# Square roots of the norms: one power on GpSimd per tile in place of a Newton chain on VectorE

## The chip, the core and the metric

The kernel runs on one core of a Trainium2 chip. The core's engines run side by side and meet through semaphores: TensorE (matmuls, which write to PSUM banks), VectorE and GpSimd (elementwise work), ScalarE (activation functions), and SyncE, which issues the DMAs. GpSimd can't read PSUM. The metric is the device time of one execution in microseconds (us); lower is better.

## What is computed

A block of attention with random features and a gated feed-forward network (FFN), on x of 4 batches, 2048 tokens, 512 channels. What the change touches is the norm of each head's query and key row:

```python
def _feature_map(x, rf):
    proj = jnp.einsum('bhnd,fd->bhnf', x, rf) / jnp.sqrt(jnp.float32(NUM_FEATURES))
    norm = jnp.linalg.norm(x, axis=-1, keepdims=True)
    return jnp.exp(proj - norm)
...
q_prime = _feature_map(q, random_features)
k_prime = _feature_map(k, random_features)
kv = jnp.einsum('bhnf,bhnd->bhfd', k_prime, v)
normalizer = jnp.einsum('bhnf,bhf->bhn', q_prime, k_prime.sum(axis=2))
out = jnp.einsum('bhnf,bhfd->bhnd', q_prime, kv) / (normalizer[..., None] + 1e-06)
...
x = x + (out @ w_out.T + b_out) * silu(ffn(xn))     # xn: x with LayerNorm
```

There are 16 heads of 32 channels, so a token has 16 key norms and 16 query norms.

## The kernel before

Tokens are worked on in tiles of 512 (`TOK`), four to a batch, as 128 partitions by four groups of tokens. For each of the four batches three stages follow one another: four **k tiles** (keys and values are projected, the keys' features summed with the values into `kvs`), four **q tiles** (query features, attention, output projection), four **FFN tiles**. The k tiles of the first batch also prepare the FFN's weights ("set-up"); the first k tile of the later batches also finishes the FFN rows of the batch before; the last k tile of each batch also projects the queries of the first q tile.

Each engine has a program written out by hand, and runs it in order. An instruction that waits for a semaphore holds up all that stands behind it on its engine. The norms go through these steps, once for each k tile and each q tile, so 32 times:

- ScalarE copies a projected group and squares it into `sqL` (`split_high`, activations at the helper's line L686); VectorE makes the low half of the copy (`split_low`, L1139) and so frees the PSUM bank; GpSimd rounds the square to 16 bit (`square_high`, L921), and VectorE makes its rest (`square_low`, L1145).
- TensorE sums the squares of each head into the PSUM tile `small` (`square_sums`); VectorE copies the 128x64 sums out (`sums_out`, L1150) into `ssb`.
- `roots` on VectorE: a bit trick on the integers as a first guess of 1/sqrt, three Newton rounds of three instructions, and a last product with `ssb`: 12 instructions on 128x64 elements (L1160 to L1175), each waiting for the one before, the result in `rsb`.
- In a k tile VectorE then copies the third group of values (`v_out`, L1180), makes `nk` out of `rsb` (L1479), copies the fourth group, and subtracts `nk` from the keys' features (`k_minus_norm`, L1186), which ScalarE puts through exp. TensorE can't make the next features before the subtraction has read the bank.
- In a q tile VectorE writes the norms as two 16-bit halves (`norm_rows`, L1209 and L1212), TensorE transposes them (`norms_T`, L462), VectorE copies them out (`norms_out`, L1218), and TensorE adds them to the query features (`minus_norms`). In q tiles 1 and 2 of the code (the norms of q tiles 2 and 3) VectorE's `out_rows` (L1237), which frees the bank of an output projection, stands right behind `norm_rows`.

GpSimd otherwise splits the normalised x of the next tile in two halves (`split_x`, L912 and L914), four times a k tile, for TensorE's transposes (L378), multiplies and adds the last rows of the FFN (`finish`, L929 and L934), and already takes two small powers, on 128x4 elements: `rsqrt_x` (L906), `ffn_root` (L938). In the last k tile each `split_x` is followed by one `square_high` of the first q tile, which needs ScalarE's square.

In what follows "q tile 0" is the first q tile of a batch; the norms of q tile t are made during q tile t-1, and those of q tile 0 at its own start. "bank" is a PSUM bank; "arena" holds several buffers of the stages.

Of the kernel before, what the change touches and what calls it, by code (L numbers as in the profile page):

```python
# [85 lines left out]
def build_program(nc, x, w_qkv, w_out, b_out, rf, w_fc, ln_w, ln_b, w_proj, c_ident, c_sel, c_heads, c_pick, out):  # L86
# [4 lines left out]
    with ExitStack() as ctx:  # L91
# [3 lines left out]
        def sem(name):  # L95
            return ctx.enter_context(nc.semaphore(name))
# [65 lines left out]
        ssb = sb("ssb", [P, SUB * HEADS], F32)  # L162
        rsb = sb("rsb", [P, SUB * HEADS], F32)
        nk = sb("nk", [P, SUB * HEADS], F32)
        rt_y = sb("rt_y", [P, SUB * HEADS], F32)
        rt_t = sb("rt_t", [P, SUB * HEADS], F32)
        mhalf = sb("mhalf", [P, SUB], F32)
        bst = sb("bst", [P, SUB, 6], F32)
        mv = sb("mv", [P, SUB, 2], F32)
# [60 lines left out]

        p_full, p_free = sem("p_full"), sem("p_free")
        a_hi, a_sq, g_sqh, v_sql = sem("a_hi"), sem("a_sq"), sem("g_sqh"), sem("v_sql")
        pe_ssq, v_ssb, v_rt1, v_root, v_nk = sem("pe_ssq"), sem("v_ssb"), sem("v_rt1"), sem("v_root"), sem("v_nk")

        f_full, f_free, a_kp = sem("f_full"), sem("f_free"), sem("a_kp")
        pe_kv, v_kva = sem("pe_kv"), sem("v_kva")
# [27 lines left out]
        PU, FU = 64, 64  # L264
        PI, WI = (32, 36, 40, 48), (44, 52, 56, 60)

        ROOT_STEPS = 11

        def kp_column(h):

# [622 lines left out]
        @block.gpsimd  # L893
        def _(pool):
            g = nc.gpsimd


            g.memset(mhalf[:, :], -0.5)
            g.memset(ones32[:, :], 1.0)
            g.memset(rfb[:, :, :], 0.0)  # L900
            g.memset(nrm[:, :, :], 0.0)
            g.memset(ones16[:, :], 1.0).then_inc(g_const, 1)

            def rsqrt_x(m):
                pool.wait_ge(ln_ve, m + 1)
                g.tensor_tensor(rstd[:, :], ve[:, :], mhalf[:, :], ALU.pow).then_inc(ln_rstd, 1)  # L906

            def split_x(m, s):
                pool.wait_ge(pe_t, 4 * m + s + 1)
                pool.wait_ge(ln_xn, 4 * m + s + 1)  # L910
                settle(pool, g_own)
                g.tensor_scalar(xhl[:, s % 2, 0, :], xln[:, s, :], 1.0, 0.0, ALU.mult, ALU.add).then_inc(ln_hi, 1)  # L912
                pool.wait_ge(ln_hi, 4 * m + s + 1)
                g.tensor_tensor(xhl[:, s % 2, 1, :], xln[:, s, :], xhl[:, s % 2, 0, :],  # L914
                                ALU.subtract).then_inc(ln_lo, 1)

            def square_high(h4, r, gg):
                pool.wait_ge(pe_ssq, r)
                pool.wait_ge(a_sq, h4 + gg + 1)
                settle(pool, g_own)  # L920
                g.tensor_scalar(sqh[:, gg, :], sqL[:, gg % 2, :], 1.0 / SQ_LIFT, 0.0, ALU.mult,  # L921
                                ALU.add).then_inc(g_sqh, 1)

            def finish(e):

                pool.wait_ge(v_u, e + 1 + 1)
                settle(pool, g_own)
                y = yb[:, ds(e % 4, 1), :].rearrange("p a d -> p (a d)")
                g.tensor_tensor(y, y, S[:, ds((e % 16) * D, D)], ALU.mult).then_inc(g_us, 1)  # L929
                pool.wait_ge(xr_in, 16 * e + 16 + 1)  # L930
                pool.wait_ge(g_us, e + 1)
                settle(pool, g_own)
                xr = xres[:, ds(e % 2, 1), :].rearrange("p a d -> p (a d)")
                g.tensor_tensor(y, y, xr, ALU.add).then_inc(g_o, 1)  # L934

            def ffn_root(n):
                pool.wait_ge(v_s5, n + 1)
                g.tensor_tensor(frs[:, :], fv[:, :], mhalf[:, :], ALU.pow).then_inc(g_rs, 1)  # L938

            def ffn_tile(n):  # L940
                ffn_root(n - 1)
                with pool.Fori(0, SUB) as q:
                    finish(4 * n - 4 + q)

            pool.wait_ge(g_const, 1)
            rsqrt_x(0)
            for s in range(SUB):
                if s == SUB - 1:
                    pool.wait_ge(v_max, 6)
                    g.partition_all_reduce(gm[:, :], mx[:, :], P, ABSMAX).then_inc(g_max, 1)  # L950
                split_x(0, s)

            def kv_tile(b, t, n, after_ffn=False, setup=None, first_q=False):
                h4, r = 32 * b + 4 * t, 8 * b + t
                rsqrt_x(n + 1)
                if after_ffn:
                    ffn_root(n - 1)
                    pool.wait_ge(pe_st, n + 1)
                    settle(pool, g_own)
                for gg in range(KD):  # L960
                    square_high(h4, r, gg)
                for s in range(SUB):
                    split_x(n + 1, s)
                    if first_q:
                        square_high(h4 + 4, r + 1, s)
                    if after_ffn and s:
                        finish(4 * n - 4 + s - 1)
                if after_ffn:
                    finish(4 * n - 1)

            def row(b, last):
                n0 = snap(pool, b * TB)
                n3 = snap(pool, b * TB + TB - 1)
                for t in range(1, TB):
                    for gg in range(KD):
                        square_high(32 * b + 16 + 4 * t, 8 * b + 4 + t, gg)
                with pool.Fori(1, TB) as t:
                    ffn_tile(snap(pool, b * TB + t))
                if last:
                    ffn_root(n3)  # L980
                    for q in range(SUB - 1):
                        finish(16 * b + 12 + q)

                    e = 16 * b + 15
                    pool.wait_ge(v_us, 1)
                    pool.wait_ge(xr_in, 16 * e + 16 + 1)
                    g.tensor_tensor(yb[:, SUB - 1, :], yb[:, SUB - 1, :], xres[:, e % 2, :], ALU.add).then_inc(g_o, 1)
                else:
                    kv_tile(snap(pool, b + 1), 0, snap(pool, n0 + TB), after_ffn=True)
                    with pool.Fori(1, TB - 1) as t:  # L990
                        kv_tile(snap(pool, b + 1), t, snap(pool, n0 + TB + t))
                    kv_tile(snap(pool, b + 1), TB - 1, snap(pool, n0 + 2 * TB - 1), first_q=True)

            for t in range(TB):
                kv_tile(0, t, t, setup=t, first_q=t == TB - 1)
            pool.wait_ge(v_tern, 8)
            with pool.Fori(0, B - 1) as b:
                row(b, False)
            row(B - 1, True)
# [3 lines left out]
        def _(dve):  # L1003
# [145 lines left out]
                dve.wait_ge(pe_ssq, r + 1)  # L1149
                v.tensor_scalar(ssb[:, :], small[:, 0:SUB * HEADS], 2.0 ** -100, None, ALU.max).then_inc(v_ssb, 1)  # L1150

            def roots(r):

                done = snap(dve, ROOT_STEPS * r)

                def after(k):
                    dve.wait_ge(v_rt1, done + k)

                dve.wait_ge(v_ssb, r + 1)
                v.tensor_scalar(rt_t[:, :].bitcast(I32), ssb[:, :].bitcast(I32), 1, None,  # L1160
                                ALU.logical_shift_right).then_inc(v_rt1, 1)
                after(1)
                v.tensor_scalar(rt_y[:, :].bitcast(I32), rt_t[:, :].bitcast(I32), -1, 0x5F3759DF, ALU.mult,
                                ALU.add).then_inc(v_rt1, 1)
                for k in range(3):
                    after(2 + 3 * k)
                    v.tensor_tensor(rt_t[:, :], rt_y[:, :], rt_y[:, :], ALU.mult).then_inc(v_rt1, 1)
                    after(3 + 3 * k)
                    v.scalar_tensor_tensor(rt_t[:, :], rt_t[:, :], -0.5, ssb[:, :], ALU.mult,
                                           ALU.mult).then_inc(v_rt1, 1)  # L1170
                    after(4 + 3 * k)
                    v.scalar_tensor_tensor(rt_y[:, :], rt_t[:, :], 1.5, rt_y[:, :], ALU.add,
                                           ALU.mult).then_inc(v_rt1, 1)
                after(ROOT_STEPS)
                v.tensor_tensor(rsb[:, :], ssb[:, :], rt_y[:, :], ALU.mult).then_inc(v_root, 1)  # L1175

            def v_out(n, u, s):
                dve.wait_ge(p_full, u + 4 + s + 1)
                dve.wait_ge(pe_kv, 4 * n + s + 1)
# [22 lines left out]
                        v.tensor_tensor(w, kvbank[r, :], w, ALU.add).then_inc(v_kva, 1)  # L1202

            def norm_rows(n, r):
                dve.wait_ge(v_root, r + 1)
                dve.wait_ge(pe_nt, n + 1)
                rs = rsb[:, :].rearrange("p (s h) -> p s h", s=SUB).unsqueeze(2).broadcast_to([P, SUB, 2, HEADS])
                both = nrm[:, :, :].rearrange("p s (c q) -> p s c q", c=2)
# [51 lines left out]
            def first_q_tile(b):  # L1260
# [1 line left out]
                clear_blocks(b)  # L1262
                split_low(u, h4, 0)
                sums_out(8 * b + 4)
                roots(8 * b + 4)
                square_low(h4, 0)
                norm_rows(4 * b, 8 * b + 4)
                kv_blocks(b, 0)
# [11 lines left out]
                reciprocals(q4 + 1, 1)  # L1280
                numerators(q4 + 1, 1)
                sums_out(8 * b + 5)
                roots(8 * b + 5)
                norm_rows(4 * b + 1, 8 * b + 5)
                attention_low(q4 + 1, 0, 1)
                reciprocals(q4 + 2, 2)
# [7 lines left out]
            def q_tile(b, t):  # L1294
# [20 lines left out]
                    return  # L1315
                out_rows(b, t - 1, 0)
                sums_out(r)
                roots(r)
                norm_rows(n + 1, r)
                out_rows(b, t - 1, 1)  # L1320
                numerators(q4 + 3, 3)
# [100 lines left out]
            def kv_tile(b, t, n, after_ffn=False, setup=None, first_q=False):  # L1422
# [43 lines left out]
                sums_out(r)  # L1466
                if setup in (1, 3):
                    make_negative(setup // 2, 0)
                roots(r)
                v_out(n, u, 2)  # L1470
                if after_ffn:
                    silu_rows(e, 0)
                if setup in (1, 3):
                    make_negative(setup // 2, 1)
                dve.wait_ge(v_root, r + 1)
                byhalf = nk[:, :].rearrange("p (s h g e) -> p s h g e", s=SUB, h=2, e=2)
                byhead = rsb[:, :].rearrange("p (s g h e) -> p s g h e", s=SUB, h=2, e=2)
                for h in range(2):
# [113 lines left out]
```

## Time and profile before

| | |
|---|---|
| median of three runs | 2203.31 us (2201.62 to 2206.01) |
| the profiled execution, and its span | 2204.29 us, 2202.5 us |
| TensorE busy | 2002.1 us (91%) |
| VectorE busy | 1585.6 us (72%) |
| ScalarE busy | 984.0 us (45%) |
| GpSimd busy | 442.5 us (20%) |

A busy share is an average over stages that differ. In a row of the timeline the first two numbers are start and duration in us, then engine, line, operation, tiles; brackets at the end give idle time of the engine just before the row, and what ended it. PE is TensorE (PEld its weight loads), DVE is VectorE, ACT ScalarE, POOL GpSimd, SP SyncE.

### The profile page before, as it was taken

The page shows a single profiled execution, that of the slowest core. Times are in us where ns is not written, and L with a number is a line of the kernel's source. Part 1 is how long each engine was busy: PE and PEld are TensorE (multiplying, and loading weights), DVE is VectorE, ACT ScalarE, POOL GpSimd, SP SyncE. Part 2 cuts the span into 40 slices and gives each one's busy share as a digit, 9 for nine tenths or more (in the row PEclk, how much of TensorE's full clock was granted, in tenths as well). Part 3 has the DMA queues.
Part 4 walks back from the last instruction along what each step waited for, and adds up shares of the span by engine and source line. Part 5 has one row for each costly group of instructions (what it writes and reads, how often), then busy time and mean ns, then how long its engine had stood idle before and what let it go on. Part 6 is the DMA issues. An engine that isn't in the chain of part 4 may idle for free. (4 is left out here: it accounts for less than half of the span.)

```text
span 2202.5 us, 41863 instructions
## 1 busy us (share of the span) xinstructions
PE 2002.1 (91%) x13720; PEld 938.0 (43%) x13752; DVE 1585.6 (72%) x2850; ACT 984.0 (45%) x1680; POOL 442.5 (20%) x434
## 2 busy tenths in 40 slices
PE   3788799999989889999989988999998997999995
PEld 1454244444445433444445533344444552444442
DVE  6777575688786566578877656658887666656888
ACT  3452334555534243455543334345553334345553
POOL 2332000022253200012234310002224320000223
PEclk9998899999999899999999989999998999999998
DMA  4130000011111000001101000000111000000002
GB/s 169 59 116 1 1 1 10 1 57 39 39 49 39 3 1 1 10 20 57 39 29 59 20 2 1 10 0 29 53 41 60 20 20 1 1 10 10 33 34 67
DMA packets 33423, 66.78 MB, mean 30 GB/s; under 512 B 3190, under 2 KB 3324, under 8 KB 32764
## 3 DMA queue, kind: packets, MB, share of 16 engines
q1 hardware_dynamic: 33276, 64.89, 8.8%
q8 instruction: 84, 1.38, 0.3%
q14 instruction: 63, 0.52, 0.1%
HBM read 48.10 MB, written 16.78 MB: 29 GB/s over the span
## 5 line engine op out<-in xcount | busy, mean ns | idle before, releaser
L352 PE MATMUL bank<-wpj,arena 128*128 (+1 forms) x2016 | 484.8, 382 | 11.6 <-DVE arena L1330 7.3
L686 ACT ACTIVATE arena<-bank 128x512 f32<-128x512 f32 (+1 forms) x560 | 321.3, 594 | 372.7 <-PE bank L352 350.8
L352 PE MATMUL bank<-xT,wfc 128*128 (+1 forms) x2048 | 481.8, 379 | 0.0
L352 PE MATMUL bank<-xT,wqkv 128*128 (+1 forms) x1536 | 377.8, 403 | 19.6 <-issue 13.0
L686 ACT ACTIVATE arena<-arena,wn 128x512 f16<-128x512 f32 x256 | 184.8, 722 | 288.2 <-PE bank L352 285.3
L352 PEld LDWEIGHTS bank<-wpj,arena 128*128 128x128 f16 x2048 | 197.0, 98 | 264.8 <-ACT xat L686 20.4
L1330 DVE SCALAR_TENSOR_TENSOR arena<-arena,wn 128x512 f16<-128x512 f32 x256 | 209.2, 817 | 139.5 <-ACT arena L686 133.8
L352 PEld LDWEIGHTS bank<-xT,wfc 128*128 (+1 forms) x2048 | 199.1, 98 | 241.2 <-issue 3.2
L352 PEld LDWEIGHTS bank<-xT,wqkv 128*128 128x128 f16 x1536 | 151.5, 103 | 237.7 <-issue 84.4
L1339 DVE TENSOR_TENSOR arena<-arena 128x512 f32<-128x512 f32 x240 | 212.3, 885 | 0.0
L1139 DVE SCALAR_TENSOR_TENSOR arena<-bank,arena 128x512 f16<-128x512 f32 x112 | 77.4, 692 | 177.5 <-ACT arena L686 177.0
L921 POOL TENSOR_SCALAR arena<-arena 128x512 f16<-128x512 f32 x128 | 80.3, 628 | 545.8 <-ACT arena L686 513.9
L929 POOL TENSOR_TENSOR xat<-xat,S (+1 forms) x63 | 95.7, 1519 | 425.4 <-DVE xat L1384 425.4
L1342 DVE TENSOR_TENSOR arena<-arena 128x512 f32<-128x512 f32 x240 | 177.0, 738 | 0.0
L352 PE MATMUL bank<-wqkv,xT 128*128 128x512 f16 x768 | 173.3, 383 | 4.0 <-DVE arena L1180 4.0
L686 ACT ACTIVATE arena<-arena,sc 128x512 f32<-128x512 f32 x128 | 85.0, 713 | 181.3 <-DVE arena L1186 181.3
L686 ACT ACTIVATE arena<-arena 128x512 f32<-128x512 f32 x256 | 157.0, 613 | 0.0
L938 POOL TENSOR_TENSOR frs<-fv,mhalf 128x4 f32<-128x4 f32 x16 | 16.2, 1015 | 543.5 <-DVE fv L1367 543.5
L352 PE MATMUL bank<-arena,kvb 128*64 128x512 f32 x512 | 123.1, 604 | 0.0
L352 PEld LDWEIGHTS bank<-wqkv,xT 128*128 (+1 forms) x768 | 74.4, 98 | 92.7 <-DVE arena L1180 4.0
L1186 DVE TENSOR_TENSOR arena<-bank,nk 128x512 f32<-128x512 f32 x128 | 82.3, 684 | 37.9 <-PE bank L352 37.1
L686 ACT ACTIVATE arena<-bank,sc 128x512 f32<-128x512 f32 x128 | 81.0, 686 | 61.1 <-PE bank L352 61.1
(156 smaller groups left out, 2205.9 us busy)
## 6 DMA issues: line engine op xcount, KB each, us to landing
S<-in_L_attn_x SPq DMA_DIRECT2D x17, 1024.0 KB, 5.3
kvb<-in_L_attn_x SPq DMA_DIRECT2D x64, 256.0 KB, 2.6
out<-xat SPq DMA_DIRECT2D x64, 256.0 KB, 2.0
S<-in_L_attn_w_qkv SPq DMA_DIRECT2D x3, 1024.0 KB, 7.4
S<-in_L_ffn_W_fc SPq DMA_DIRECT2D x3, 1024.0 KB, 4.7
S<-in_L_ffn_W_proj SPq DMA_DIRECT2D x3, 1024.0 KB, 9.1
xat<-in_L_attn_w_out SPq DMA_DIRECT2D x1, 1024.0 KB, 11.7
xat<-in_L_ffn_W_fc SPq DMA_DIRECT2D x1, 1024.0 KB, 4.7
```

The source lines that it names most:

```text
L352: return nc.tensor.matmul(o, lhsT, rhs, start=start, stop=stop, skip_group_check=True, **kw)
L686: return nc.scalar.activation(o, i, f, **kw)
L921: g.tensor_scalar(sqh[:, gg, :], sqL[:, gg % 2, :], 1.0 / SQ_LIFT, 0.0, ALU.mult, ALU.add).then_inc(g_sqh, 1)
L929: g.tensor_tensor(y, y, S[:, ds((e % 16) * D, D)], ALU.mult).then_inc(g_us, 1)
L938: g.tensor_tensor(frs[:, :], fv[:, :], mhalf[:, :], ALU.pow).then_inc(g_rs, 1)
L1139: v.scalar_tensor_tensor(dst[:, 1, g, :], proj[g % 2][:, :], QK_DOWN, dst[:, 0, g, :], ALU.mult, ALU.subtract).then_inc(p_free, 1)
L1186: v.tensor_tensor(kp[:, s % 2, h * D:(h + 1) * D].rearrange("p (h f) -> p h f", f=NF), feat[h][:, :].rearrange("p (h f) -> p h f", f=NF), ...
L1330: v.scalar_tensor_tensor(gl[:, i, :], gbuf[:, i, :], wn[:, ds(j, 1)], gh[:, i, :], ALU.mult, ALU.subtract).then_inc(v_gl, 1)
L1339: v.tensor_tensor(accg, accg, gbuf[:, i, :], ALU.add).then_inc(v_accg, 1)
L1342: v.tensor_tensor(accs, accs, gsq[:, i, :], ALU.add).then_inc(v_accs, 1)
```

## The change

`roots` goes from VectorE's program into GpSimd's, as one power of `ssb` with an exponent tile that holds 0.5 everywhere. GpSimd waits for `ssb`, and for the readers of the root before it (`v_nk`, `v_nl`). VectorE's readers wait for `g_root` in place of `v_root`. In a k tile the power stands between the second and the third `split_x`. In the last k tile the squares of the first q tile move one place back in GpSimd's program, behind the power, and that q tile's own root ends the k tile's program. In q tiles the power of the next tile follows its four squares.

```diff
-        rt_y = sb("rt_y", [P, SUB * HEADS], F32)
-        rt_t = sb("rt_t", [P, SUB * HEADS], F32)
+        phalf = sb("phalf", [P, SUB * HEADS], F32)
...
             g.memset(mhalf[:, :], -0.5)
+            g.memset(phalf[:, :], 0.5)
...
+            def roots(r, nk, nq):
+                pool.wait_ge(v_ssb, r + 1)
+                pool.wait_ge(v_nk, nk)
+                pool.wait_ge(v_nl, nq)
+                settle(pool, g_own)
+                g.tensor_tensor(rsb[:, :], ssb[:, :], phalf[:, :], ALU.pow).then_inc(g_root, 1)
...
                 for s in range(SUB):
                     split_x(n + 1, s)
-                    if first_q:
-                        square_high(h4 + 4, r + 1, s)
+                    if s == 1:
+                        roots(r, n, 4 * b)
+                    if first_q and s:
+                        square_high(h4 + 4, r + 1, s - 1)
                     if after_ffn and s:
                         finish(4 * n - 4 + s - 1)
                 if after_ffn:
                     finish(4 * n - 1)
+                if first_q:
+                    square_high(h4 + 4, r + 1, SUB - 1)
+                    roots(r + 1, n + 1, n - 3)
...
                     for gg in range(KD):
                         square_high(32 * b + 16 + 4 * t, 8 * b + 4 + t, gg)
+                    roots(8 * b + 4 + t, 4 * b + 4, 4 * b + t)
...
-            def roots(r):
-
-                done = snap(dve, ROOT_STEPS * r)
-
-                def after(k):
-                    dve.wait_ge(v_rt1, done + k)
-
-                dve.wait_ge(v_ssb, r + 1)
-                v.tensor_scalar(rt_t[:, :].bitcast(I32), ssb[:, :].bitcast(I32), 1, None,
-                                ALU.logical_shift_right).then_inc(v_rt1, 1)
-                after(1)
-                v.tensor_scalar(rt_y[:, :].bitcast(I32), rt_t[:, :].bitcast(I32), -1, 0x5F3759DF, ALU.mult,
-                                ALU.add).then_inc(v_rt1, 1)
-                for k in range(3):
-                    after(2 + 3 * k)
-                    v.tensor_tensor(rt_t[:, :], rt_y[:, :], rt_y[:, :], ALU.mult).then_inc(v_rt1, 1)
-                    after(3 + 3 * k)
-                    v.scalar_tensor_tensor(rt_t[:, :], rt_t[:, :], -0.5, ssb[:, :], ALU.mult,
-                                           ALU.mult).then_inc(v_rt1, 1)
-                    after(4 + 3 * k)
-                    v.scalar_tensor_tensor(rt_y[:, :], rt_t[:, :], 1.5, rt_y[:, :], ALU.add,
-                                           ALU.mult).then_inc(v_rt1, 1)
-                after(ROOT_STEPS)
-                v.tensor_tensor(rsb[:, :], ssb[:, :], rt_y[:, :], ALU.mult).then_inc(v_root, 1)
...
             def norm_rows(n, r):
-                dve.wait_ge(v_root, r + 1)
+                dve.wait_ge(g_root, r + 1)
...
                 sums_out(8 * b + 4)
-                roots(8 * b + 4)
                 square_low(h4, 0)
                 norm_rows(4 * b, 8 * b + 4)
...
                 sums_out(r)
                 if setup in (1, 3):
                     make_negative(setup // 2, 0)
-                roots(r)
                 v_out(n, u, 2)
...
-                dve.wait_ge(v_root, r + 1)
+                dve.wait_ge(g_root, r + 1)
```

GpSimd's program in the last k tile, from the second half of a split on. Before, with the rounded squares (L921) of the first q tile between the splits (L912, L914); the bracket names the semaphores waited for:

```order
L914 TENSOR_TENSOR xhl<-S,xhl 128x512 [waits ln_hi]
L921 TENSOR_SCALAR arena<-arena 128x512 [waits pe_ssq,a_sq]
L912 TENSOR_SCALAR xhl<-S 128x512 [waits pe_t,ln_xn]
L914 TENSOR_TENSOR xhl<-S,xhl 128x512 [waits ln_hi]
L921 TENSOR_SCALAR arena<-arena 128x512 [waits pe_ssq,a_sq]
```

In the changed kernel the same lines are L920 (square), L911 and L913 (split), and L928 is the power:

```order
L913 TENSOR_TENSOR xhl<-S,xhl 128x512 [waits ln_hi]
L911 TENSOR_SCALAR xhl<-S 128x512 [waits pe_t,ln_xn]
L913 TENSOR_TENSOR xhl<-S,xhl 128x512 [waits ln_hi]
L928 TENSOR_TENSOR rsb<-ssb,phalf 128x64 [waits v_nl,v_ssb,v_nk]
L920 TENSOR_SCALAR arena<-arena 128x512 [waits pe_ssq,a_sq]
```

The second split no longer has a square ahead of it; the first square now stands behind the power.

VectorE's program at the start of q tile 0, from the last steps of the root to the norms (L1145 is `square_low`, L1209 and L1212 `norm_rows`). Before:

```order
L1172 SCALAR_TENSOR_TENSOR rt_y<-rt_t,rt_y 128x64 [waits v_rt1]
L1157 REGISTER_ALU
L1175 TENSOR_TENSOR rsb<-ssb,rt_y 128x64 [waits v_rt1]
L1145 SCALAR_TENSOR_TENSOR arena<-arena 128x512 [waits g_sqh]
L1206 ISA [waits v_root]
L1209 TENSOR_SCALAR nrm<-rsb 128x8x16 [waits pe_nt]
L1212 SCALAR_TENSOR_TENSOR nrm<-rsb,nrm 128x4x16 [waits v_nh]
```

In the changed kernel, from `sums_out` (L1162) on:

```order
L1162 TENSOR_SCALAR ssb<-bank 128x64 [waits pe_ssq]
L1157 SCALAR_TENSOR_TENSOR arena<-arena 128x512 [waits g_sqh]
L1193 ISA [waits g_root]
L1196 TENSOR_SCALAR nrm<-rsb 128x8x16 [waits pe_nt]
L1199 SCALAR_TENSOR_TENSOR nrm<-rsb,nrm 128x4x16 [waits v_nh]
```

Between the sums and the norms only `square_low` (now L1157) is left on VectorE, and it waits for a square that GpSimd issues after the power.

## Rows read from the trace of the kernel before

**Rows 1.** Page, part 1: busy us, share of the span, instructions of each engine.
```profile
PE 2002.1 (91%) x13720; PEld 938.0 (43%) x13752; DVE 1585.6 (72%) x2850; ACT 984.0 (45%) x1680; POOL 442.5 (20%) x434
```

**Rows 2.** Groups of GpSimd by form: count, busy us, mean ns, idle before.
```profile
L921 POOL TENSOR_SCALAR arena<-arena 128x512 f16<-128x512 f32 x128 | 80.3, 628 | 545.8 <-ACT arena L686 513.9 <-issue 27.5 <-DVE wpj L1049 2.4
...
L906 POOL TENSOR_TENSOR rstd<-ve,mhalf 128x4 f32<-128x4 f32 x17 | 18.6, 1093 | 136.5 <-DVE ve L1067 136.2
...
L898 POOL MEMSET mhalf<- 128x4 f32 x1 | 0.1, 101 | 0.3 <-POOLq L1576 0.3
```

**Rows 3.** Timeline (start, duration, engine): a small power and its reader.
```profile
86.81 1.01 POOL L906 TENSOR_TENSOR rstd<-ve,mhalf 128x4 f32<-128x4 f32 x1 [12.83 <-DVE ve L1067]
...
87.97 0.58 DVE L1072 TENSOR_SCALAR xsc<-rstd 128x4 f32<-128x4 f32 x1
```

**Rows 4.** Tile `rt_t`: one of the Newton chain's operations, ns min/median/max.
```profile
L1167 DVE TENSOR_TENSOR rt_t<-rt_y x96: 224/225/227, 61.7 to 1915.8; 128x64 f32<-128x64 f32 x96
```

**Rows 5.** Timeline, a middle k tile.
```profile
653.15 0.22 DVE L1150 TENSOR_SCALAR ssb<-bank 128x64 f32<-128x64 f32 x1
...
659.13 1.29 DVE L1186 TENSOR_TENSOR arena<-bank,nk 128x512 f32<-128x512 f32 x2
...
660.56 0.85 PE L352 MATMUL bank<-rfb,arena 64*128 64x128 f16 x24 [0.92 <-DVE arena L1186]
```

**Rows 6.** Timeline, the first k tile of a later batch.
```profile
611.46 0.22 DVE L1150 TENSOR_SCALAR ssb<-bank 128x64 f32<-128x64 f32 x1
...
616.09 0.38 DVE L1479 TENSOR_SCALAR nk<-rsb,sc 128x32 f32<-128x32 f32 x2
...
616.98 1.34 DVE L1376 SCALAR_TENSOR_TENSOR xat<-A_bc,nm,xat 128x512 f32<-128x512 f32 x1
...
619.90 1.27 DVE L1186 TENSOR_TENSOR arena<-bank,nk 128x512 f32<-128x512 f32 x2
```

**Rows 7.** Timeline, the last k tile of a batch.
```profile
719.37 0.23 DVE L1150 TENSOR_SCALAR ssb<-bank 128x64 f32<-128x64 f32 x1
...
728.29 2.75 PE L352 MATMUL bank<-xT,wqkv 128*128 x12
...
734.27 1.03 PE L378 MATMUL bank<-ident,xhl 128*128 128x128 f16 x8 [2.45 <-POOL xhl L914]
```

**Rows 8.** Timeline, q tile 0.
```profile
760.03 0.21 DVE L1150 TENSOR_SCALAR ssb<-bank 128x64 f32<-128x64 f32 x1
...
763.22 0.68 DVE L1145 SCALAR_TENSOR_TENSOR arena<-arena 128x512 f16<-128x512 f16 x1
...
763.82 0.22 DVE L1209 TENSOR_SCALAR nrm<-rsb 128x128 f16<-128x128 f32 x1
```

**Rows 9.** Timeline, the norms of q tile 1, and TensorE's wait for them.
```profile
783.29 0.21 DVE L1150 TENSOR_SCALAR ssb<-bank 128x64 f32<-128x64 f32 x1
...
786.60 0.23 DVE L1209 TENSOR_SCALAR nrm<-rsb 128x128 f16<-128x128 f32 x1
...
794.25 0.61 PE L352 MATMUL bank<-nrmT,nsel 64*128 64x512 f16 x2 [5.80 <-DVE nrmT L1218]
```

**Rows 10.** Timeline, the norms of q tile 2, and the output projections.
```profile
821.75 0.21 DVE L1150 TENSOR_SCALAR ssb<-bank 128x64 f32<-128x64 f32 x1
...
825.68 0.74 DVE L1237 SCALAR_TENSOR_TENSOR S<-bank,sc,bo_h 128x512 f32<-128x512 f32 x1
...
826.89 2.75 PE L352 MATMUL bank<-wo,S 128*128 128x512 f16 x12
```

**Rows 11.** Timeline, the first set-up k tile.
```profile
60.97 0.21 DVE L1150 TENSOR_SCALAR ssb<-bank 128x64 f32<-128x64 f32 x1
...
69.06 1.29 DVE L1186 TENSOR_TENSOR arena<-bank,nk 128x512 f32<-128x512 f32 x2
```

**Rows 12.** Timeline, twelve matmuls after a wait, at the start of q tile 0.
```profile
752.97 5.30 PE L352 MATMUL bank<-xT,wqkv 128*128 x12 [3.78 <-issue]
```

More of the change, by code:

```diff
@@ L232, in build_program @@
         a_hi, a_sq, g_sqh, v_sql = sem("a_hi"), sem("a_sq"), sem("g_sqh"), sem("v_sql")
-        pe_ssq, v_ssb, v_rt1, v_root, v_nk = sem("pe_ssq"), sem("v_ssb"), sem("v_rt1"), sem("v_root"), sem("v_nk")
+        pe_ssq, v_ssb, g_root, v_nk = sem("pe_ssq"), sem("v_ssb"), sem("g_root"), sem("v_nk")
         f_full, f_free, a_kp = sem("f_full"), sem("f_free"), sem("a_kp")
@@ L265, in build_program @@
         PI, WI = (32, 36, 40, 48), (44, 52, 56, 60)
-        ROOT_STEPS = 11
         def kp_column(h):
@@ L1282, in first_q_tile @@
                 sums_out(8 * b + 5)
-                roots(8 * b + 5)
                 norm_rows(4 * b + 1, 8 * b + 5)
@@ L1468, in kv_tile @@
                     make_negative(setup // 2, 0)
-                roots(r)
                 v_out(n, u, 2)
```

## The prediction

> **What bounds the kernel now.** I read the page's busy table first, then the operations of VectorE that the change deletes, then the timeline around one tile of each kind, and last GpSimd's rows. TensorE is busy 91% of the span and VectorE 72%, GpSimd 20% [rows 1]: on average TensorE is the limit and GpSimd looks free. But the norms are not average work. In each of 32 tiles (four batches of four k tiles and four q tiles) a chain runs from the squares' sums on TensorE over VectorE (`ssb`, root, norms) back to TensorE, and it is to be asked of each tile whether TensorE waits for its end. In q tile 1 it does: it stood 5.80 us until the norms' transposed copy was there [rows 9]. In a middle k tile the keys' features waited 0.92 us for VectorE's subtraction [rows 5]. So a longer root has nowhere to hide in those tiles beyond a few us, and a shorter one gains only where TensorE was already waiting.
>
> **What is removed.** Twelve VectorE instructions a tile (eleven steps and the last product) of about 225 ns each [rows 4], one behind the other. From the end of `ssb` to the first reader of the root took 3.10 us in q tile 1 (783.50 to 786.60) [rows 9]. That is 32 x 3.1 = 99 us of VectorE's stream, an upper bound on any gain.
>
> **What is added.** One power on 128x64 elements a tile on GpSimd, and a hop to it and back. The hop back takes 0.15 us (a power ends at 87.82, its reader on VectorE starts at 87.97) [rows 3]; I take the same for the way there, 0.3 us for both. The power itself is shown only on 128x4 elements: 1.01 us as the usual value, 1.09 in the mean, with 17 of them [rows 2, 3]. The bounds for 64 columns: if all of it is fixed cost, 1.0 us; if none is, sixteen times that, 16.2 us. Which is nearer? On the same engine a pass over 512 columns takes 0.63 us, and filling four columns takes 0.10 us [rows 2]. So an ordinary instruction's fixed part is 0.1 us, and a four-column power costs more than a 512-column pass. What is left, some 0.8 to 0.9 us, is arithmetic of four columns, or a start-up of the power that no other row of this engine has anything like. I take the former: fixed part 0.2 us (twice the fill's, for two inputs), (1.01 - 0.2)/4 = 0.203 us a column, 0.2 + 64 x 0.203 = 13.2 us. With the hop the root is ready L = 13.5 us after `ssb` ends, where it was 3.1.
>
> The Trainium skill ("GPSIMD Engine Reference", 3.1 Elementwise) gives about 2.6 cycles at 1.2 GHz for an element of a two-input operation on GpSimd; by that, estimated, sixty more columns would add 0.13 us, the power would stay near 1.1 us, and the time would be that of the first rival below. No row here shows a wider power; the four columns at 1.01 us [rows 2, 3] are far over that rate already. The Trainium skill (same page, 2.1 Instruction dispatch) also calls such an instruction a software loop over the elements; that would be a cost by column, as I take it.
>
> **Who waits for it, tile by tile.** VectorE runs in order, so at the wait for the root everything behind it stands: in k tiles the last value copy and the subtractions that TensorE's next features need, in q tiles the norms, the freeing of output banks and the numerators. From `nk` to the first subtraction it needs 0.89 us where nothing else intervenes (616.09 to 616.98) and 3.81 us with the FFN rows between (616.09 to 619.90) [rows 6].
> - Middle k tile, 6 of them: subtraction at 653.37 + 13.5 + 0.89 = 667.8 where it was 659.13 [rows 5]: +8.6 us. TensorE already waited on it, so all of it counts: 52 us.
> - First k tile of a batch, 3: 611.68 + 13.5 + 3.81 = 629.0 against 619.90 [rows 6]: +9.1, 27 us. VectorE's stream is shorter here by 3.1 us; the root's wait takes that back.
> - Last k tile, 3: the next projection needs the last value copy: 719.60 + 13.5 + 0.89 + 0.1 = 734.1 against 728.29, +5.8. Here something is also given back: the change moves the first q square on GpSimd from before to behind the second split, and TensorE's transposes waited 2.45 us for that split (734.27) [rows 7]. Net +3.4, 10 us.
> - Set-up k tiles, 4: 61.18 + 13.5 + 0.89 = 75.6 against 69.06 [rows 11]: +6.5, taken for all four, 26 us.
> - q tile 0, 4: GpSimd issues the square of the next tile only after the power, and VectorE's `square_low` stands ahead of the norms: 760.24 + 13.5 + 0.63 (square) [rows 2] + 0.60 = 775.0 against 763.82 [rows 8]: +11.2, 45 us.
> - q tile 1, 4: 783.50 + 13.5 = 797.0 against 786.60 [rows 9]: +10.4, 42 us.
> - q tiles 2 and 3, 8: the output rows that free a bank start at 821.96 + 13.5 + 0.62 = 836.1 (0.62 = the 3.72 us from `ssb` to 825.68, less 3.10), end 0.74 later, and the projection that needs the bank starts at 836.9 against 826.89 [rows 10]: +10.0, 80 us. Before, it had 0.5 us to spare, so this is a new stall.
>
> Sum: 52 + 27 + 10 + 26 + 45 + 42 + 80 = 282 us.
>
> **After a wait TensorE is slow for a while.** Twelve matmuls after a wait of 3.78 us took 5.30 us [rows 12], the same twelve without one 2.75 us [rows 7]. New long waits stand in q tiles 2 and 3 (8 x 2.55 = 20 us) and in about ten k tiles, whose next matmuls are shorter; half, 10 x 1.3 = 13 us. The other tiles had such a wait before. Together +33 us.
>
> The profiled execution took 2204.29 us (span 2202.5); 2204.3 + 282 + 33 = 2519, and it stands 1 us over the median of 2203.31, so **2518 us**, 14% slower. Costed at nothing: the extra fill of `phalf` (once, 0.1 us at the start), the semaphores, and the last moves of squares, which wait for TensorE's projections in any case.
>
> **Rivals.**
> - *The power is mostly fixed cost* (near 1.0 us, L = 1.3): faster. q tile 1 gains 3.10 - 1.3 = 1.8 us, x4 = 7. q tile 0 gains 763.82 - (760.24 + 1.3 + 0.63 + 0.60) = 1.05, x4 = 4. The last k tiles gain the 2.45 us wait, x4 with the set-up's = 10. The first k tiles gain at most 3.1 x 3 = 9; half of it, 5, since VectorE then meets TensorE's value projection. Middle k tiles and q tiles 2 and 3 gain nothing, as TensorE or the projection is what is late there. Sum 26: **2178 us**. For it: GpSimd is idle, a flat price would be that of the row as it is. Against it: no fixed part of that size in any other row [rows 2].
> - *A price between* (some start-up, then 3.5 to 7 us in all). At 5 us, L = 5.3: middle +0.4 x 6, first +0.9 x 3, last -2.45 x 4, q0 +2.95 x 4, q1 +2.2 x 4, q2/q3 +1.8 x 8: +31, **2235 us**. The sign turns near a power of 3.5 us (L = 3.8: q tiles +2.8 + 5.8 + 2.6, k tiles -1.8 - 9.8, about zero): below that the change is a gain, above it a loss.
> - *The lost time hides under other work* (change as if not made, 2203): TensorE's waits in rows 5 and 9 are waits for this very chain, so there is no cover for more than some 4 us; only with a power close to 3.5 us does it come out level.
>
> **How the numbers follow.** A cost by column, 9.5 to 16.2 us: 0.70. It gives 2518 at 13.2 us; each us of the power is worth about 32 us, so 2400 to 2615 over its own bounds. The price between: 0.13 (2205 to 2400). Mostly fixed: 0.14. Level: 0.03. What this kernel can tell from no change is about 0.2%. Faster 0.14, same 0.03, slower 0.83. For 8 in 10 the range takes the likeliest case and the upper part of the one between: 2230 to 2615; it leaves out the fixed price.
>
> **What would show it.** In the trace of the changed kernel: the duration of the 128x64 power (13 us, or 1); VectorE waiting on GpSimd's root in all 32 tiles, some 10 us each; in q tiles 2 and 3 the third output projection waiting on VectorE's rows; in the last k tile no wait of the transposes for GpSimd's split; VectorE's busy time down by some 84 us (32 x 12 x 0.22). I am wrong if the power costs under 3.5 us, or if the tiles have cover that I have not seen: then the power is long, but the tiles grow by less than computed.

## The result, and the profile after

The changed kernel takes **2437.69 us** (2435.03 to 2439.44, four runs), 1.1059 times the time of the kernel before (95% interval 1.1039 to 1.1078): some 233 us, or 7.3 us for each of the 32 tiles. The forecast was 2518 us with 2230 to 2615 as its range. The profiled execution has a span of 2436.6 us, 234.1 more than before. One run of e4 below, 3013 us at a granted clock of 0.65 where the others show 0.97, stands apart and is in none of the times.

The page's first part, with the same columns as [rows 1]:

```profile
PE 2045.7 (84%) x13752; PEld 957.4 (39%) x13752; DVE 1505.1 (62%) x2466; ACT 984.3 (40%) x1680; POOL 783.5 (32%) x467
```

VectorE is relieved by 80.5 us of work, GpSimd has 341 us more, and no engine is busy throughout. Two numbers hold the whole loss. TensorE's busy time is up by 43.6 us for the same matmuls, so they ran slower (the trace of before lacks 32 of the 13752 records; that of e1, the same kernel with all of them, shows 2002.0 us); and the time in which it was not busy went from 200.4 us (2202.5 - 2002.1) to 390.9, up by 190.5. That is 234.1 together.

The power itself, from the view of its line (ns min/median/max; then who waited for it, us and times):

```profile
L928 POOL TENSOR_TENSOR rsb<-ssb,phalf x32: 10544/10549/11396, 63.1 to 2139.6; 128x64 f32<-128x64 f32 x32
...
who waited for it (us, times):
  DVE nrm L1196: 130.2, 12
  DVE nk L1462: 123.7, 16
```

10.55 us, and VectorE waited for it in 28 of the 32 tiles, some 9 us each; in the other four (q tile 0) it waited for the square that GpSimd issues after the power (46.0 us in all). How this reaches TensorE stands in the table of waits (us in total, times, longest):

```profile
PE bank L350 <- DVE arena L1173: 115.1, 20, 11.7
PE bank L460 <- DVE nrm L1199: 95.7, 12, 10.7
PE bank L460 <- issue: 35.0, 4, 8.8
...
PE bank L376 <- POOL xhl L913: 26.1, 2, 13.8
```

L1173 is the subtraction of the k tiles; TensorE waited 38.6 us for it before. L460 is the transposes of the norms: their wait for the norms was 6.8 us before; the row with "issue" is q tile 1, 3.8 us before. The last row was 41.2 us in six waits: four are gone, those of the last k tiles.

A middle k tile (the timeline, start and duration first), to be laid beside [rows 5]:

```profile
717.96 0.23 DVE L1162 TENSOR_SCALAR ssb<-bank 128x64 f32<-128x64 f32 x1
718.39 10.55 POOL L928 TENSOR_TENSOR rsb<-ssb,phalf 128x64 f32<-128x64 f32 x1
...
728.98 0.73 DVE L1462 TENSOR_SCALAR nk<-rsb,sc 128x32 f32<-128x32 f32 x2 [7.62 <-POOL rsb L928]
...
730.22 1.27 DVE L1173 TENSOR_TENSOR arena<-bank,nk 128x512 f32<-128x512 f32 x2
...
731.64 1.46 PE L350 MATMUL bank<-rfb,arena 64*128 64x128 f16 x24 [7.19 <-DVE arena L1173]
...
734.00 1.92 PE L350 MATMUL bank<-arena 128*33 128x64 f32 x32
...
738.99 0.84 PE L350 MATMUL bank<-rfb,arena 64*128 64x128 f16 x24
```

Read the chain down the rows: sums out, 0.2 us to GpSimd, 10.55 us of power, 0.04 us back, `nk`, the subtraction, and only then TensorE, after 7.19 us where it had stood 0.92 [rows 5]. Then the last number: the same 24 matmuls took 1.46 us behind the wait and 0.84 some 7 us later. The view by stretches shows the granted clock (its column PEclk, third from the end, as a share of full speed). The same 160 matmuls before (first row) and after:

```profile
660.50:666.60 6.10, 6.04 (x160) 5.28 (x160) 4.62 (x8) 3.36 (x6) 2.93 (x3) 1.00 0.19 32
...
731.60:740.30 8.70, 8.66 (x160) 7.55 (x160) 4.61 (x8) 3.34 (x6) 1.77 (x2) 0.65 0.33 100
```

They took 6.10 us before, all at 1.00, which is 2.4 GHz. The 0.65 after is a mixture of the two levels, 1.2 GHz at first and then 2.4, and they took 8.70.

The norms of q tile 2, which answer to [rows 10]:

```profile
921.43 0.21 DVE L1162 TENSOR_SCALAR ssb<-bank 128x64 f32<-128x64 f32 x1
921.91 10.54 POOL L928 TENSOR_TENSOR rsb<-ssb,phalf 128x64 f32<-128x64 f32 x1 [4.01 <-DVE ssb L1162]
...
933.02 0.74 DVE L1224 SCALAR_TENSOR_TENSOR S<-bank,sc,bo_h 128x512 f32<-128x512 f32 x1
...
933.16 0.61 PE L460 MATMUL bank<-ident,nrm 128*128 128x128 f16 x4 [6.65 <-DVE nrm L1199]
...
933.91 5.26 PE L350 MATMUL bank<-wo,S 128*128 128x512 f16 x12
```

A wait of 6.65 us where there was none, and the twelve output projections behind it took 5.26 us, at a granted clock of 0.52, instead of 2.75 [rows 10].

### The profile page after: what moved, and what is told of

The parts are those of the page before. It is cut to its first block and busy times, and to the rows that moved or that the text cites. A ratio compares the mean times of both kernels' runs of the same rounds, so it can differ in the third digit from the quotient of the medians.

```text
span 2436.6 us, 41368 instructions
## 1 busy us (share of the span) xinstructions
PE 2045.7 (84%) x13752; PEld 957.4 (39%) x13752; DVE 1505.1 (62%) x2466; ACT 984.3 (40%) x1680; POOL 783.5 (32%) x467
## 5 line engine op out<-in xcount | busy, mean ns | idle before, releaser
L350 PE MATMUL bank<-xT,wqkv 128*128 (+1 forms) x1536 | 383.2, 407 | 35.4 <-DVE arena L1167 13.0
L928 POOL TENSOR_TENSOR rsb<-ssb,phalf 128x64 f32<-128x64 f32 x32 | 339.3, 10602 | 111.7 <-DVE ssb L1162 110.2
L920 POOL TENSOR_SCALAR arena<-arena 128x512 f16<-128x512 f32 x128 | 83.7, 654 | 396.4 <-ACT arena L684 357.1
L350 PE MATMUL bank<-rfb,arena 64*128 64x128 f16 x1536 | 68.1, 249 | 115.1 <-DVE arena L1173 115.1
L1157 DVE SCALAR_TENSOR_TENSOR arena<-arena 128x512 f16<-128x512 f16 x128 | 94.5, 748 | 51.0 <-POOL arena L920 46.0
```

The lines of the kernel that those rows point to most:

```text
L350: return nc.tensor.matmul(o, lhsT, rhs, start=start, stop=stop, skip_group_check=True, **kw)
L928: g.tensor_tensor(rsb[:, :], ssb[:, :], phalf[:, :], ALU.pow).then_inc(g_root, 1)
L1157: v.scalar_tensor_tensor(sql[:, g, :], sqh[:, g, :], -SQ_LIFT, sqL[:, g % 2, :], ALU.mult, ALU.add).then_inc(v_sql, 1)
```

## The experiments

Two questions were open: where the price of the power comes from, and whether every tile pays it at its own place. Ratios are to the kernel before, run on the same chip; a ratio times 2204.5 us gives the differences in us below.

### e1: the power by columns

At the end of the kernel before, on GpSimd:

```diff
+                    for op in (ALU.pow, ALU.add):
+                        for width in (1, 2, 4, 8, 16, 32, 64):
+                            g.tensor_tensor(S[:, c:c + width], ssb[:, 0:width], ones32[:, 0:width], op)
+                            c += width
+                    g.tensor_tensor(S[:, c:c + 128], ones32[:, :], ones32[:, :], ALU.pow)
...
+                    g.tensor_tensor(S[:, c:c + 128], ones32[:, :], ones32[:, :], ALU.add)
```

> The kernel before, with GpSimd instructions added behind its last result: a power of 1, 2, 4, 8, 16, 32 and 64 columns (exponent 1), an addition of the same widths, then a power and an addition of 128 columns. Their results go nowhere. Price by column: the two known points, 1.01 us for 4 columns and 10.55 us for 64, give 0.159 us a column and 0.38 us fixed, so about 0.54, 0.69, 1.01, 1.65, 2.9, 5.5, 10.55 and 20.7 us, on one line. Rival, a step: the power works through blocks of many columns, so that 8, 16 and 32 columns cost the same as 64, or as 4. The additions should stay below 0.5 us at 64 columns. The execution gets longer by the sum, some 43 us by the line.

2244.3 us (one run). GpSimd's groups by form (count, busy us, mean ns) in the stretch of the powers:

```profile
L993 POOL TENSOR_TENSOR S<-ssb,ones 128x64 f32<-128x64 f32 x1 | 10.5, 10547 | 0.0
L993 POOL TENSOR_TENSOR S<-ssb,ones 128x32 f32<-128x32 f32 x1 | 5.4, 5427 | 0.0
L993 POOL TENSOR_TENSOR S<-ssb,ones 128x16 f32<-128x16 f32 x1 | 2.9, 2900 | 0.0
L993 POOL TENSOR_TENSOR S<-ssb,ones 128x8 f32<-128x8 f32 x1 | 1.6, 1636 | 0.0
...
L993 POOL TENSOR_TENSOR S<-ssb,ones 128x4 f32<-128x4 f32 x1 | 1.0, 1006 | 0.0
```

The same view of the stretch behind it, with the widest power (L995) and the additions:

```profile
L995 POOL TENSOR_TENSOR S<-ones 128x128 f32<-128x128 f32 x1 | 20.7, 20733 | 0.0
...
L997 POOL TENSOR_TENSOR S<-ones 128x128 f32<-128x128 f32 x1 | 0.4, 398 | 0.0
L993 POOL TENSOR_TENSOR S<-ssb,ones 128x32 f32<-128x32 f32 x1 | 0.3, 251 | 0.0
...
L993 POOL TENSOR_TENSOR S<-ssb,ones 128x4 f32<-128x4 f32 x1 | 0.2, 203 | 0.0
```

From 4 to 128 columns the power is a straight line: (20733 - 1006)/124 = 159 ns a column, with 0.37 us fixed. The theory of a price by column stands, a flat one or a step is out. Exponent 1 costs what 0.5 does (10547 ns here, 10549 in the changed kernel). An addition of four columns takes 0.20 us, of 128 columns 0.40.

The Trainium skill ("GPSIMD Engine Reference", 3.1 Elementwise) gives about 2.6 cycles at 1.2 GHz for an element of a two-input operation, an estimated 2.2 ns a column. The additions agree in size, (398 - 203)/124 = 1.6 ns; the power is a hundred times that, and the measurement decides. That it goes by the column agrees with the Trainium skill (same page, 2.1 Instruction dispatch), where such an instruction is a loop in software.

### e2: the price almost taken away

```diff
-            g.memset(phalf[:, :], 0.5)
+            g.memset(phalf[:, :], 2.0 ** -8.5)
...
-                g.tensor_tensor(rsb[:, :], ssb[:, :], phalf[:, :], ALU.pow).then_inc(g_root, 1)
+                g.tensor_tensor(rsb[:, :], ssb[:, :], phalf[:, :], ALU.mult).then_inc(g_root, 1)
```

> The changed kernel with a multiplication of 128x64 elements in the power's place (by a constant that brings the sums near their roots), everything else as changed; the roots are left out. Theory (the price of the power alone makes the loss): the root is there about 0.6 us after the sums, and by the sums of the prediction q tile 1 gains 2.5 us x 4, q tile 0 1.75 x 4, the last k tiles 2.45 x 4, the first k tiles some 1.5 x 3: about 31 us below the kernel before, 2173 us. Rival (the move itself costs: a second engine in the chain, GpSimd's queue in order, more waits): not faster than before, 2204 us or more.

2157.56 us, ratio 0.9793 (0.9779 to 0.9808): 46 us faster than before. The waits, the engine, the order and the hops are those of the changed kernel, and the instruction takes 0.32 us. All of these together leave a gain, so the loss is the duration of one instruction. It came out 15 us under the forecast. The stretches from one `ssb` to the next that got shorter in every batch are the first k tiles of the later batches (1.5 to 2.2 us), the last (3.9 to 5.3), q tile 0 (1.7 to 4.0) and q tile 1 (1.7 to 3.3). Where the gain exceeds the chain's or the wait's length, slow matmuls can have gone with the wait, as in e3. In q tile 0 the rows show it: the twelve projections behind the wait took 2.76 us in three batches and 4.45 in the fourth, 4.35 to 5.14 before.

### e3: the new order alone

Newton's steps back on VectorE, the squares as in the change:

```diff
-                    if first_q:
-                        square_high(h4 + 4, r + 1, s)
+                    if first_q and s:
+                        square_high(h4 + 4, r + 1, s - 1)
...
+                if first_q:
+                    square_high(h4 + 4, r + 1, SUB - 1)
```

> The kernel before, with one part of the change alone: in the last k tile of a batch the squares of the first q tile stand one place later in GpSimd's program, behind the second split. Roots stay on VectorE. Theory: TensorE's transposes no longer wait 2.45 us for that split in four tiles; 10 us less than before, 2194 us. Rival: the wait only moves to the next thing on the way (ScalarE's squares, VectorE's copies), 2204 us.

2186.89 us, ratio 0.9926 (0.9913 to 0.9939): 16 us faster. The last k tile, which answers to [rows 7]:

```profile
726.04 2.75 PE L352 MATMUL bank<-xT,wqkv 128*128 x12
728.73 0.84 PE L352 MATMUL bank<-rfb,arena 64*128 64x128 f16 x24
729.51 0.62 PE L378 MATMUL bank<-ident,xhl 128*128 128x128 f16 x8
729.97 2.75 PE L352 MATMUL bank<-xT,wqkv 128*128 x12
```

The 2.45 us before the transposes are gone. So is what followed them: the transposes took 1.03 us [rows 7] and take 0.62, the next twelve projections took 4.04 us before and take 2.75. The granted clock of that stretch was 0.65 and is 1.00. In these rows the move is worth 2.45 + 0.41 + 1.29 = 4.1 us; by the stretches from one `ssb` to the next it is worth 3.3 to 4.4 us in the four batches (3.6 in this one, as 0.6 us more is waited at the next stage), 15.5 in all, and little elsewhere.

### e4 and e7: the power on 16 and on 32 columns

```diff
+            g.memset(rsb[:, :], 362.0)
...
-                g.tensor_tensor(rsb[:, :], ssb[:, :], phalf[:, :], ALU.pow).then_inc(g_root, 1)
+                g.tensor_tensor(rsb[:, 0:16], ssb[:, 0:16], phalf[:, 0:16], ALU.pow).then_inc(g_root, 1)
```

(e7 with 32 for 16.)

> The changed kernel with the power on 16 of the 64 columns; the other roots are left out (a constant near their size stands there). Price by column: 2.9 us, so the root is there 3.2 us after the sums; by the prediction's terms q tile 0 +0.85 x 4, q tile 1 +0.1 x 4, first k tiles -1.2 x 3, last k tiles -2.45 x 4, the rest 0: 10 us below the kernel before, 2194 us, on the gaining side of the 3.5 us at which the sign was said to turn. Rival (a fixed price, or a loss that comes with the move): 2437 us, or above 2204.

2187.80 us (the median of five runs), ratio 0.9936 (0.9923 to 0.9949), with a power of 2.90 us. That is 6 us under the forecast, and the rival is out.

> The changed kernel with its power on 32 of the 64 columns; the roots of the other heads are left out (a constant stands there), so the instruction takes 5.43 us. Theory that every microsecond of the instruction beyond Newton's chain is paid in full in all 32 tiles, the low clock after the wait included: a straight line from the run at 2.90 us (2189) to the changed kernel at 10.55 us (2438) has 32.6 us for each microsecond, so 2189 + 2.53 x 32.6 = 2271 us. Rival: TensorE's low clock after a wait is paid only for the long waits and not for one of some 2 us, and some tiles have slack left at 2.90 us; then the line is bent and this lies at 2230 to 2255.

2261.68 us, ratio 1.0256 (1.0239 to 1.0273), with 5.43 us: between the two forecasts, 7 us from the nearer end of the rival's. With e2 and the changed kernel there are four prices on one kernel:

| power | ratio | difference | slope from the row above |
|---|---|---|---|
| 0.32 us (multiply) | 0.9793 | -46 us | |
| 2.90 us | 0.9936 | -14 us | 12 us for each us |
| 5.43 us | 1.0256 | +56 us | 28 |
| 10.55 us | 1.1059 | +233 us | 35 |

Thirty-two tiles that each pay in full make a slope of 32. Below 2.90 us most tiles have slack: in e4 the middle k tiles and q tiles 2 and 3 take as long as before. Beyond 5.43 us the slope is a little over 32, above all through the middle k tiles: 0.8 us longer than before in e7 and 8.7 in the changed kernel, 7.9 us for 5.12 us of power. Rows of e7, a middle k tile first:

```profile
679.96 0.85 PE L350 MATMUL bank<-rfb,arena 64*128 64x128 f16 x24 [1.73 <-DVE arena L1174]
680.74 0.62 PE L376 MATMUL bank<-ident,xhl 128*128 128x128 f16 x8
...
888.78 0.40 PE L460 MATMUL bank<-ident,nrm 128*128 128x128 f16 x4 [1.54 <-DVE nrm L1200]
889.53 4.44 PE L350 MATMUL bank<-wo,xat 128*128 128x512 f16 x12 [0.35 <-DVE S L1225]
```

In the k tile (first two rows) the wait is 1.73 us, 0.81 more than before, and the matmuls behind it run at full speed (granted clock 1.00 from 679.9 to 686.0 us): that tile pays 0.8 us, no low clock. At the norms of q tile 3 (last two rows) waits of 1.54 and 0.35 us are followed by twelve matmuls of 4.44 us at a granted clock of 0.62, 1.69 more than the 2.75 at full speed. So the line is bent, as the rival said, but its reason held for the k tiles only. The formulas of the prediction without any low clock give about 2247 us for this kernel; eight q tiles (2 and 3 of each batch) at 1.69 us are 13.5 more, 2261.

The 16 us that the new order gives back (e3) are in all four rows of the table. Against e3 the power of 2.90 us comes out level: 2187.80 and 2186.89 us, ratios 0.9936 and 0.9926. There the root is ready 2.90 + 0.25 = 3.15 us after the sums, with the hop; Newton's chain took 3.10.

### e5 and e6: the power in one kind of tile alone

e5 in the k tiles, Newton's steps kept in the q tiles; e6 the other way round. Both have the order of the change. In e5, GpSimd's program loses two calls and VectorE's `roots` comes back for the q tiles (e6 in the mirror image):

```diff
-                    roots(r + 1, n + 1, n - 3)
...
-                    roots(8 * b + 4 + t, 4 * b + 4, 4 * b + t)
...
+                roots(8 * b + 4, 4 * b)
...
+                roots(8 * b + 5, 4 * b + 1)
...
+                roots(r, n + 1)
```

> The power makes the roots of the sixteen k tiles, Newton's steps those of the sixteen q tiles; the order of the squares is that of the change. Theory: the cost sits at each tile's own wait, so the two halves add. In the changed kernel the stretches that begin at a k tile's sums are 96 us longer than before in all, gain of the new order included, so this kernel is forecast at 2203.5 + 96 = 2300 us, with the q tiles as before. Rival: what VectorE waits for in one kind of tile is paid partly in the other (a buffer that comes free late, a clock that stays low into the next stretch, GpSimd's queue); then the halves don't add, and this one and its twin are together off the sum by 20 us or more.

2301.94 us, ratio 1.0440 (1.0422 to 1.0457): +97 us.

> The twin: the power in the sixteen q tiles, Newton's steps in the sixteen k tiles, squares in the order of the change. Theory that each wait is paid where it stands: the q stretches were 136 us longer, and the new order alone gave back 17, so 2203.5 + 136 - 17 = 2323 us; k stretches as in the kernel with the order alone. This and the k half, less the order counted twice, then give the changed kernel: 2300 + 2323 - 2187 = 2436. Rival as there: off that sum by 20 us or more.

2326.21 us, ratio 1.0544 (1.0524 to 1.0564): +120 us. Both came out within 4 us of their forecasts. The order's gain is in both, so the sum is 97 + 120 + 16 = 233 us, and the changed kernel's is 233. The tables of waits of e5 and of e6 say the same of VectorE, row by row:

```profile
DVE nk L1492 <- POOL rsb L932: 123.8, 16, 8.7
```

```profile
DVE nrm L1223 <- POOL rsb L932: 130.2, 12, 10.9
```

123.7 and 130.2 us in the changed kernel. Each wait is paid where it stands; nothing of it beyond the spread of the runs (some 7 us in such a sum) is handed on or recovered in the other kind of tile.

### e8: the chain kept and made shorter

The order of e3, and two of Newton's rounds instead of three, so nine VectorE instructions a tile rather than twelve:

```diff
-        ROOT_STEPS = 11
+        ROOT_STEPS = 8
...
-                for k in range(3):
+                for k in range(2):
```

> The kernel before with the order of the squares as in the change and with two of Newton's rounds in place of three (nine VectorE instructions for a tile rather than twelve). The chain of 3.10 us gets three dependent steps shorter, about 0.8 us. Theory that only the last k tile and the first two q tiles of each batch have the chain in TensorE's way: where the roots all but vanished (the multiply in place of the power) the stretches k0, q0 and q1 gave 2.1, 1.7 to 4.0 and 1.7 to 3.3 us, and k1, k2, q2, q3 nothing, so 0.8 x 4 tiles x 4 batches = 13 us at most, some 8 us below the order alone: 2179. Rival: the chain is hidden, as its twelve small steps lie beside TensorE's work everywhere but in the last k tile; then 2187, as with the order alone.

2171.82 us, ratio 0.9855 (0.9832 to 0.9879): 32 us faster than the kernel before, 16 more than the order alone where 8 were expected. It beats both kernels. The rival (hidden) is out. The norms of q tile 0 reach TensorE 0.78 us earlier in every batch. The 16 us against e3 lie in q tile 0 (6.8 in four), the set-up k tiles (2.7), the first k tiles (2.7), q tile 1 (2.0) and one q tile 3 (1.6). The first batch shows one way in which more comes of it than the chain's length (the time from `ssb` at 223.63 to the twelve projections was 7.36 in e3 and is 6.59):

```profile
229.90 0.39 PE L352 MATMUL bank<-nrmT,nsel 64*128 64x512 f16 x2 [2.01 <-DVE nrmT L1220]
230.22 2.76 PE L352 MATMUL bank<-xT,wqkv 128*128 x12
```

In e3 these twelve took 4.45 us behind the same wait of 2.00 us, at a granted clock of 0.61; here it is 1.00. In e8 they took 2.76 in two batches and 4.36 and 4.20 in the others; in e3, 2.76 in one batch of four and 4.45 to 5.20 in the rest. Which of such short waits the low clock follows, these rows do not tell.

## Why the prediction was right, and where it missed

The direction and its reason held: the power costs by the column, VectorE stands behind it in every tile, and TensorE behind VectorE. By the prediction's own steps, in us over all tiles of a kind (each stretch runs from one `ssb` to the next; "resized" is the same working with the root ready 10.8 us after `ssb`, as measured, rather than 13.5):

| tiles | forecast | resized | measured |
|---|---|---|---|
| middle k, 6 | 52 | 35 | 52.0 |
| first k, 3 | 27 | 19 | 20.1 |
| last k, 3 | 10 | 2 | 3.4 |
| set-up k, 4 | 26 | 15 | 21.8 |
| q tile 0, 4 | 45 | 34 | 37.3 |
| q tile 1, 4 | 42 | 31 | 28.7 |
| q tiles 2 and 3, 8 | 80 | 58 | 69.0 |
| low clock | 33 | 33 | (in the rows above) |
| before the first `ssb` | | | 1.7 |
| sum | 315 | 228 | 234 |

- **The mis-sized term is the price of the power.** The step was "fixed part 0.2 us (twice the fill's, for two inputs), (1.01 - 0.2)/4 = 0.203 us a column", 13.2 us. e1 measured 0.37 fixed and 0.159 a column, 10.55 us. A fixed part that was 0.17 us too low, divided by four columns and multiplied by 64, is 2.7 us, less the 0.17 itself; with a hop of 0.25 for 0.3 the root was ready 2.7 us sooner than forecast, and 32 tiles make 86 us of it: the forecast resized is 2204 + 228 = 2432 us, measured 2437.7. The choice of end (by column rather than flat) is what decided the sign; e1 shows it was the right row to lean on, and that one row of four columns left its slope 28% off.
- **The hop** was taken at 0.3 us both ways; the rows show 0.2 to 0.35 there and 0.03 back, some 0.25 together. Right.
- **The low clock** was 33 us, its size "half, 10 x 1.3" in k tiles. TensorE's busy time shows 43.6, and the place differs. In a middle k tile the shortfall of the resized forecast is 8.7 - 5.9 = 2.8 us. Some 0.35 of it is the way from `nk` to the subtraction, 728.98 to 730.22 = 1.24 us, where the prediction took 0.89 up to a row of the FFN (L1376) and not up to a subtraction [rows 6]. The rows give the rest: key features, transposes and sums behind the wait run at half speed until 737 us (first features 1.46 for 0.85, transposes 1.04 for 0.62, sums 1.92 for 1.09, second features 1.46 for 0.84). That is 2.5 us, about the full 2.55 and not half, in each. That the table's first row ends at the forecast number, 52, is luck: two errors that cancel, a power too long and a low clock too short.
- **q tiles 2 and 3**: the new stall is there, as forecast, but in front of the transposes of the norms (6.65 us), which stand ahead of the third projection in TensorE's program; the projection's own wait for `out_rows` shows only in e7, 0.35 us. The twelve matmuls behind it take 5.1 to 5.3 us in q tiles 2 and 4.0 to 4.1 in q tiles 3, where 5.3 was forecast for all eight. The moment is nearly the same, the name of the wait was not.
- **q tile 0**: VectorE did wait for the square behind the power, 46.0 us in four tiles. **q tile 1**: the 5.80 us of [rows 9] did not grow; the longer wait, 8.75 us, stands one step earlier, at the transposes, and 4.95 us remain at the old place. Nor was that wait all for the root, as the prediction read it: with the root almost free (e2) 4.39 us of it are left.
- **Last k tile**: the new order was costed at the visible wait, 2.45 us; e3 measured 3.3 to 4.4, since the slow matmuls behind the wait went too.
- **VectorE's busy time** was to fall by 84 us and fell by 80.5.
- **The rivals**: a flat price was to give 2178 us near 1.0 us; e2, at 0.32 us, gave 2158. The sign was to turn at a power of 3.5 us; between e4 and e7 it turns at 2.90 + 14/28 = 3.4 us. "Hidden" fell with the result itself, 233 us; e5 and e6, whose halves add up to the whole, show that neither kind of tile hides any of it.

## What to carry to other kernels

Before an operation is moved to an idle engine, ask what one instruction there costs at this width, and put that against the length of the chain, not against the work saved: twelve VectorE instructions of 3.1 us in all were cheaper than one of 10.55, and the whole change would have been level at 3.4 us. Keep parts of a change apart when looking for such a point: 16 us of gain from the new order are in that 3.4; for the root alone the balance lies near 2.9 us (e3 and e4), about the chain's length less the hop. Where only a narrow row of the operation exists, run it at two widths; a slope from one row carries the guess of its fixed part, multiplied by the width. And cost a wait of TensorE with the matmuls behind it: here a 2.45 us wait was worth 4 us, and 190 us of waits brought 44 us of slower matmuls.

## What the runs showed of the hardware

- The power on GpSimd costs 0.37 us and 0.159 us for each column of 128 partitions, whatever the exponent (1 or 0.5) and the data (ones or sums); an addition of 128 columns takes 0.40 us, the power 20.73.
- In the second and fourth set-up tile, beside VectorE's work for `make_negative`, the power took 11.40 us instead of 10.55. The shorter instructions in its place grew there too: 1.17 us instead of 0.32 (e2), 3.92 and 4.11 instead of 2.90 (e4), 6.41 and 6.28 instead of 5.43 (e7). So it is some 0.85 to 1.2 us whatever the length; the cause was not tried.
- The low clock is not a function of the wait just before it alone: behind waits of 2.0 us the same twelve projections took 2.76 us in some batches and 4.20 to 5.20 in others, and behind 1.73 us in a k tile there was none.
